# Two graph layers over 5000 nodes: node order, adjacency loads, spills and the last pairs rearranged

**Trace summary.** How to read it: one execution, slowest core, us unless ns; L and a number is a source line. 1 busy time by engine, 2 the same in 40 slices (tenths; PEclk the granted TensorE clock), 3 DMA queues, 4 the chain that set the end, 5 groups by cost and what they waited for, 6 DMA issues and landing times.

```text
span 740.1 us, 17223 instructions
## 1 busy us (share of the span) xinstructions
PE 656.2 (89%) x6527; PEld 574.8 (78%) x6527; DVE 602.9 (81%) x1312; ACT 573.5 (77%) x789; POOL 134.0 (18%) x194
## 2 busy tenths in 40 slices
PE   0689998999899999953778999999999999999994
PEld 0579997998799999942556888888888888888883
DVE  6767675576566876865999999999999999999993
ACT  3798875777587777744888989797979797989793
POOL 3916013435344542001220000000000000000000
PEclk9999998999999999985999999999999999999997
DMA  8999999999999999111004040404060000000000
GB/s 184 109 108 202 199 155 213 110 214 209 121 103 111 112 105 108 23 33 39 0 2 153 2 153 0 153 0 153 0 208 0 14 0 14 4 11 7 7 13 16
DMA packets 36571, 62.28 MB, mean 84 GB/s; under 512 B 9679, under 2 KB 30081, under 8 KB 35236
## 3 DMA queue, kind: packets, MB, share of 16 engines
q0 software_dynamic: 12800, 25.01, 33.8%
q1 hardware_dynamic: 22678, 36.00, 14.2%
q10 hardware_dynamic: 1038, 0.56, 0.3%
HBM read 121.15 MB, written 15.40 MB: 185 GB/s over the span
## 4 chain that ended last, share of the span: by engine, by line
PE 74%; DVE 7%; DMA 7%; issue 4%; ACT 4%; POOL 1%; SPq 1%; another core or an unknown queue 0%; ACTq 0%; DVEq 0%
PE ps L569 43%; PE ps L507 20%; PE ps L491 10%; DMA arena<-in_adj_dram 6%; DVE arena L1074 4%; PE ps L523 1%; ACT mask L685 1%; ACT arena L763 1%; DMA xs<-in_x_dram 1%; ACT arena L637 1%; SPq L324 1%; POOL arena L405 1%; PE ps L516 1%; DVE arena L1087 1%
## 5 line engine op out<-in xcount | busy, mean ns | idle before, releaser
L569 PE MATMUL ps<-arena 128*128 128x258 f16 x3200 | 362.9, 274 | 26.1 <-DVE arena L1087 10.3
L569 PEld LDWEIGHTS ps<-arena 128*128 128x128 bf16 x3200 | 311.3, 98 | 77.7 <-issue 13.6
L1074 DVE SCALAR_TENSOR_TENSOR arena<-arena,mask 128x500 bf16<-128x500 f32 x400 | 282.8, 750 | 0.0
L685 ACT ACTIVATE mask<-ps 128x1000 fp8e5<-128x1000 f32 x200 | 199.0, 1009 | 55.6 <-PE ps L491 54.1
L753 ACT ACTIVATE arena<-arena 128x1000 bf16<-128x1000 bf16 x200 | 198.6, 1037 | 35.2 <-PE ps L569 18.2
L507 PE MATMUL ps<-arena 128*128 128x257 f16 x1600 | 213.4, 276 | 0.5 <-DVE arena L1025 0.2
L1025 DVE TENSOR_SCALAR arena<-mask 128x1000 fp8e5<-128x1000 uint8 x200 | 139.0, 696 | 89.4 <-ACT mask L685 86.6
L507 PEld LDWEIGHTS ps<-arena 128*128 128x128 fp8e5 x1600 | 149.2, 98 | 19.9 <-DVE arena L1025 1.4
L491 PE MATMUL ps<-arena 128*128 128x125 fp8e5 x1400 | 109.2, 223 | 18.6 <-DMA arena<-in_adj_dram 10.4
L405 POOL DMA_DIRECT2D arena<-in_adj_dram x140 | 95.4, 688 | 126.7 <-PE ps L491 115.8
L491 PEld LDWEIGHTS ps<-arena 128*128 128x128 fp8e5 x1400 | 93.9, 100 | 26.5 <-DMA arena<-in_adj_dram 13.1
(11 more groups left out here) (132 smaller groups left out, 310.1 us busy)
## 6 DMA issues: line engine op xcount, KB each, us to landing
mask_spill<-mask SPq DMA_DIRECT2D x5, 2500.0 KB, 13.8
mask<-mask_spill SPq DMA_DIRECT2D x5, 2500.0 KB, 9.1
arena<-in_adj_dram POOLq DMA_DIRECT2D x35, 327.7 KB, 20.6
arena<-in_adj_dram POOLq DMA_DIRECT2D x35, 219.2 KB, 18.1
arena<-f_row SPq DMA_DIRECT2D x10, 250.0 KB, 6.3
xs<-in_x_dram SPq DMA_DIRECT2D x9, 256.0 KB, 6.0
arena<-in_L_gnn_h_dram SPq DMA_DIRECT2D x9, 256.0 KB
out_dram<-xs SPq DMA_DIRECT2D x10, 224.0 KB
```

What stands on the lines that cost most here:

```text
L569: last = nc.tensor.matmul(acc_b[:, t, m, :], src[:, p % 4, j * GW + t * RB:j * GW + t * RB + P], xm[:, k, m].rearrange("p h c -> p (h c)") ...
L685: nc.scalar.activation(mask[:, g % HALF, o * KS:(o + 1) * KS, t * RB:(t + 1) * RB].rearrange("p (b k) c -> p b k c", b=2), banks_of(("octe ...
L1074: last = nc.vector.scalar_tensor_tensor(vbuf[:, p % 4, j * GW:(j + 1) * GW], f1b[:, dsn(q % HALF * GW, GW)], nf2[:, k:k + 1], m, ALU.is_gt ...
```

**Timings so far.**

| what | value |
|---|---|
| median of 3 runs | 740.76 us (738.41 to 740.77) |
| profiled execution | 741.88 us; its span 740.1 us |
| TensorE busy, granted clock of the span | 656.2 us (89%), 0.969 |
| VectorE busy | 602.9 us (81%) |
| ScalarE busy | 573.5 us (77%) |
| line 491, block matmuls | 1,600, mean 223 ns (the page's row of 1,400) |
| hardware queue 1 | 22,678 packets, 36.00 MB, 14.2% of 16 engines' span |
| first block matmul | 22.02 us after the start |
| stage one, its last block matmuls | 317.9 us |

**Reference program.**

```python
h = relu(layernorm(x))                       # x: 5000 x 128, adj: 5000 x 5000 of 0 and 1
A = adj * (y @ y.T)                          # y: one-hot classes, 5000 x 16
A = A / maximum(sum(abs(A), axis=1), 1e-12)
x = x + 0.9 * (A @ h) + 0.1 * h0
h = relu(layernorm(x))
Wh = h @ W                                   # W: 128 x 128
e = leaky_relu(Wh @ a1 + (Wh @ a2).T, 0.2)
att = softmax(where(adj > 0, e, -9e15))      # by row
x = x + relu(att @ Wh)
```

**Patch.** Partition p of group g now holds the four nodes g\*500 + 4p to 4p+3 (before: p, p+125, p+250, p+375 of the group). So x, h0 and the output are moved in one piece of four rows a partition, a unit's adjacency rows are every fourth row of the group, and a block is every fourth column. From the fifth unit on an adjacency row is loaded in one piece with one semaphore. Each spill is issued in four parts of 32 partitions, seven octets apart. The last turn of stage two is written out: TensorE holds its last four pairs and takes them tile by tile, and the rows at the end go in three parts (tiles 0 and 1, tile 2, tile 3), each stored when done.

```diff
-PITCH = N + 8
-CUT = 2 * 2 * GR + 4
+PITCH = N + 16
+CUT = 2 * 2 * GR + 16
-TAIL = (range(0, T - 1), range(T - 1, T))
+TAIL = (range(0, 2), range(2, 3), range(3, 4))
+HELD = 4
+H0_AT = 7
+SPILL_PARTS, SPILL_STEP = 4, 7
...
-        def tiles(src, g, n=T, lo=0, hi=P):
-            return bass.AP(tensor=src.tensor, offset=src.offset + (g * GR + lo) * F,
-                           ap=[[F, hi - lo], [RB * F, n], [1, F]])
+        def tiles(src, g, lo=0, hi=P, t=0, n=T):
+            return bass.AP(tensor=src.tensor, offset=src.offset + (g * GR + T * lo + t) * F,
+                           ap=[[T * F, hi - lo], [F, n], [1, F]])
...
-            for g in range(GROUPS):
-                if 2 <= g + 1 < GROUPS:
-                    sp.wait_ge(blk_v, g * PER)
+            for s in range(STEPS):
+                g, l = s // PER, s % PER
+                if l == 0 and 2 <= g + 1 < GROUPS:
+                    sp.wait_ge(blk_v, s)
...
-                load_tiles(h0buf, h0, g, h0_in)
-                if g < HALF:
-                    sp.wait_ge(mask_set, (g + 1) * PER)
-                    sp.dma_start(spill[g], mask[:, g].rearrange("p k c -> p (k c)").bitcast(U8)
-                                 ).then_inc(spilled[g], 16)
+                if l == H0_AT:
...
+                    load_tiles(h0buf, h0, g, h0_in)
+                d, i = (s - PER) // SPILL_STEP // SPILL_PARTS, (s - PER) // SPILL_STEP % SPILL_PARTS
+                if s >= PER and (s - PER) % SPILL_STEP == 0 and d < HALF:
+                    sp.wait_ge(mask_set, max(s, (d + 1) * PER))
+                    n = P // SPILL_PARTS
+                    sp.dma_start(spill[d][i * n:(i + 1) * n],
+                                 mask[i * n:(i + 1) * n, d].rearrange("p k c -> p (k c)").bitcast(U8)
+                                 ).then_inc(spilled[d], 16)
...
-                c0, c1 = ((0, CUT), (CUT, N))[piece]
                 for lo, hi in ((0, WIDE), (WIDE, RB)):
-                    pool.dma_start(block_of(u)[lo:hi, c0:c1], adj[u * RB + lo:u * RB + hi, c0:c1]
-                                   ).then_inc(landed(u)[0][piece], 16)
+                    rows = bass.AP(tensor=adj.tensor, offset=adj.offset + (u // T * GR + T * lo + u % T) * N + c0,
+                                   ap=[[T * N, hi - lo], [1, c1 - c0]])
+                    pool.dma_start(block_of(u)[lo:hi, c0:c1], rows
+                                   ).then_inc(landed(u)[0] if rest is None else rest, 16)
...
+            for u in range(FIRST):
+                load(u, 0, CUT)
+            for u in range(FIRST):
+                load(u, CUT, N, adj_rest[u])
             for u in range(FIRST, UNITS):
-                load(u, 0)
-                load(u, 1)
+                load(u)
...
-                    c = k // T * GR + k % T * RB
+                    c = k // T * GR + k % T
                     last = nc.tensor.matmul(banks[:, i // 4, i % 4 * RB:(i % 4 + 1) * RB],
-                                            block_of(u)[:, c:c + P], pick[:, g % 2, t * RB:(t + 1) * RB],
+                                            block_of(u)[:, c:c + T * P:T], pick[:, g % 2, t:GR:T],
                                             start=True, stop=True)
...
+            def turn(q, first=False, held=0):
+                for p in range(PAIRS - held):
...
+                if held:
+                    pe.wait_ge(mp_set, q * PAIRS + PAIRS)
+                    pe.wait_ge(mn_set, q * PAIRS + PAIRS)
+                    for t in range(T):
+                        for p in range(PAIRS - held, PAIRS):
+                            last = products(p, t)
+                        last.then_inc(tile_done, 1)
...
-            with pe.Fori(1, GROUPS) as q:
+            with pe.Fori(1, GROUPS - 1) as q:
                 turn(q)
+            turn(GROUPS - 1, held=HELD)
...
-            evacuate(GROUPS - 1)
-            for i, tiles in enumerate(TAIL):
-                edgeless(GROUPS - 1, i, tiles)
-                divide(GROUPS - 1, i, tiles)
+            evacuate(GROUPS - 1, range(0, 3))
+            edgeless(GROUPS - 1, 0, TAIL[0])
+            divide(GROUPS - 1, 0, TAIL[0])
+            evacuate(GROUPS - 1, range(3, T))
...
+            last_sums(0)
+            last_mean(0)
+            last_sums(1)
+            last_result(0)
+            last_mean(1)
+            last_sums(2)
+            last_result(1)
+            last_mean(2)
+            last_result(2)
```

More of the change, by code:

```diff
@@ L183, in graph_layers @@
         beyond = at(10360, SLOTS * PITCH // 4).rearrange("p (s c) -> p s c", s=SLOTS)[:, :, N // 4:PITCH // 4]
-        gbuf = at(16620, 1024, F8).rearrange("p (s k c) -> p s k c", s=4, k=KS)
-        gpad = at(16620, 1024, U8).rearrange("p (n c) -> p n c", c=P)[:, :, RB:P]
-        pick = at(17644, 250, F8).rearrange("p (s c) -> p s c", s=2)
+        gbuf = at(16632, 1024, F8).rearrange("p (s k c) -> p s k c", s=4, k=KS)
+        gpad = at(16632, 1024, U8).rearrange("p (n c) -> p n c", c=P)[:, :, RB:P]
+        pick = at(17656, 250, F8).rearrange("p (s c) -> p s c", s=2)
         za = at(18944, 512 * Z_SLOTS).rearrange("p (s t c) -> p s t c", s=Z_SLOTS, t=T)
@@ L219, in graph_layers @@
         sums = [v.rearrange("p (t c) -> p t c", t=T)
-                for v in (stage[:, 0:T * (F + F1)], at(17894, T * (F + F1)))]
+                for v in (stage[:, 0:T * (F + F1)], at(17906, T * (F + F1)))]
         valid2, valid2h = const[:, 4:5], const[:, 5:6]
@@ L247, in graph_layers @@
         h0_in, h0_added = sem("h0_in"), sem("h0_added")
-        adj_in = [[sem(f"adj_in{i}_{j}") for j in range(2)] for i in range(SLOTS)]
-        once_in = [[sem(f"once_in{i}_{j}") for j in range(2)] for i in range(ONCE)]
+        adj_in = [sem(f"adj_in{i}") for i in range(SLOTS)]
+        adj_rest = [sem(f"adj_rest{u}") for u in range(FIRST)]
+        once_in = [sem(f"once_in{i}") for i in range(ONCE)]
         once_codes = sem("once_codes")
@@ L321, in load_tiles @@
             def load_tiles(dst, src, g, done):
[L323 to L328, removed]
+                hi = P if g < GROUPS - 1 else RB
+                sp.dma_start(dst[0:hi], tiles(src, g, 0, hi)).then_inc(done, 16)
             for g in range(GROUPS):
@@ L333, in _ @@
                 load_tiles(xs[:, g * T:(g + 1) * T, :], x, g, x_in[g])
-            for g in range(GROUPS):
-                if 2 <= g + 1 < GROUPS:
-                    sp.wait_ge(blk_v, g * PER)
+            for s in range(STEPS):
+                g, l = s // PER, s % PER
+                if l == 0 and 2 <= g + 1 < GROUPS:
+                    sp.wait_ge(blk_v, s)
                     sp.dma_start(pick[RB:P, (g + 1) % 2].bitcast(U8),
                                  codes[:, (g + 1) * GR:(g + 2) * GR]).then_inc(pick_in[(g + 1) % 2], 16)
[L340 to L343, removed]
-                load_tiles(h0buf, h0, g, h0_in)
-                if g < HALF:
-                    sp.wait_ge(mask_set, (g + 1) * PER)
-                    sp.dma_start(spill[g], mask[:, g].rearrange("p k c -> p (k c)").bitcast(U8)
-                                 ).then_inc(spilled[g], 16)
+                if l == H0_AT:
+                    if g:
+                        sp.wait_ge(h0_added, g)
+                    else:
+                        sp.wait_ge(h_set, GROUPS)
+                    load_tiles(h0buf, h0, g, h0_in)
[6 more added lines that the diff above has]
+                                 ).then_inc(spilled[d], 16)
             sp.wait_ge(f1t_set, 1)
@@ L365, in _ @@
                     sp.wait_ge(v_set, (q + 1) * PAIRS)
-                    sp.wait_ge(spilled[q], 16)
+                    sp.wait_ge(spilled[q], 16 * SPILL_PARTS)
                     sp.dma_start(mask[:, q].rearrange("p k c -> p (k c)").bitcast(U8), spill[q]).then_inc(reloaded, 16)
@@ L377, in _ @@
                 for d in done:
-                    sp.wait_ge(out_ready, d + (len(TAIL) if d == GROUPS - 1 else 1))
                     g = (d + HALF) % GROUPS
[L380 to L383, removed]
+                    for i, part in enumerate(TAIL if d == GROUPS - 1 else (range(T),)):
+                        sp.wait_ge(out_ready, d + i + 1)
+                        t, n = part[0], len(part)
+                        for lo, hi in ((0, WIDE), (WIDE, RB)):
+                            sp.dma_start(tiles(out, g, lo, hi, t, n), xs[lo:hi, g * T + t:g * T + t + n, :]
+                                         ).then_inc(out_done, 16)
+            sp.wait_ge(out_done, 16 * 2 * (GROUPS - 1 + len(TAIL)))
         @block.gpsimd
@@ L397, in _, with load @@
                                     base=0, pattern=[[-1, RB]], channel_multiplier=1).then_inc(diag_set, 1)
-            def load(u, piece):
-                if u >= SLOTS + ONCE and piece == 0:
+            def load(u, c0=0, c1=N, rest=None):
+                if u >= SLOTS + ONCE:
                     pool.wait_ge(blk_v, LAST[last_in_slot(u)] + 1)
-                c0, c1 = ((0, CUT), (CUT, N))[piece]
```

(79 more changed lines are left out.)

**Estimate beforehand.** The prediction took transfers to bound stage one, with the adjacency queue barely keeping up with TensorE. It summed 740.8 - 6 (stall) - 1.5 (start) - 2 (end) = 731 us, range 722 to 742.

**Outcome.** Change in run time: -1.0%.

The kernel after the change takes 733.23 us (median of 4 runs, 732.71 to 733.48) against 740.76 us before (738.41 to 741.48): a ratio of 0.990, 95% interval 0.988 to 0.992.

What follows compares the result with a forecast made beforehand.

Steps and rivals of the forecast that it cites:

- the stall: Stage one, TensorE's waits in two stretches: 6 of near 11 us would go.
- the start: Beginning of the kernel: 1.5 us gained.
- strided operands: Stage one's 1,600 block matmuls reading fp8 blocks at stride 4: no cost in the sum, 35 us as the strongest counter-case.
- the spread: Spills over a longer stretch of stage one: no fewer bytes, but later units' surplus pays for them, some 2 us.
- the surplus of the adjacency stream: Stage one: a unit's transfer takes 6.25 us, TensorE eats it in about 6.6 us, so the queue barely keeps up.
- Cheaper pieces of x and h0: Transfers in 2 KB instead of 512-byte pieces: 4 us of transfer time saved on x, 5 us on h0.
- whole rows: Adjacency loads: a unit that must have landed whole starts later by up to 2.6 us, once.
- the rival: Block matmuls slowed a tenth by stride-4 reads: 35 us more, 766 us; slower by over 0.5% given 0.16.
- The tail: End of the kernel: 3.6 us less behind TensorE's end, 1.4 us of TensorE idling for held pairs, leaving 2 us.

**Why the prediction was right in its sum and wrong in its terms.**

The forecast was 731 us, in a range of 722 to 742; 733.23 was measured. The sum held by luck: one gain was set too low (the stall, 6 us where 12.2 us went), one had the wrong sign (the start, 1.5 us gained where 1.5 us were lost), and one cost was left out of the sum (strided operands, 4 us).

**Main cause: spreading the spills.** Before, TensorE lost 12.2 us of stage one (against its own pace without waits), nearly all in two stalls. Both began with a wait of 3.7 us for adjacency rows, with octets at half pace behind it. The five spills of 2.5 MB were issued from octet 20 to octet 100 of 200 (an octet is eight block matmuls and the eight products made of them), each as soon as its masks were complete, and the adjacency stream, which needs nearly all of the engines' time, fell behind. With nothing changed in the kernel before but the spills (four parts, seven octets apart, to octet 153) and the place of the h0 loads, whose first four were issued within 0.5 us of before, it took 732.45 us instead of 740.76, and the loss was 2.5 us instead of 12.2. The whole change gives 733.23, so that this part alone accounts for all of the measured gain. A spill issued by SyncE took 13.8 us beside the adjacency stream issued by GpSimd, and the reload of the same 2.5 MB, with hardly any other traffic, 9.1 us. The Trainium skill's page "DMA: Bandwidth & Descriptors", section "Issuing engines are not separate DMA queues", has transfers of all issuing engines interleave on the same 16 engines; these two times agree with it.

**The step that failed first: how much the spread brings.** The forecast let 6 of 11 us of stall go and gave the spread only 2 us, since it "moves no bytes away". Measured, the spread removes 9.7 us with the old order of nodes and 5.3 us with the new one. That bytes are not fewer is true, but 133 octets in place of 80 give the surplus of the adjacency stream longer to pay for them. The forecast also read that surplus too small: it set 6.6 us of TensorE for a unit (five octets of 1.32 us) against 6.25 us of transfer, but twenty octets took 27.87 us, 6.97 us for a unit, as other matmuls stand between. By these numbers, an estimate, 53 more octets (10.6 units) are worth 7.6 us of transfers, not 3.7. This bookkeeping is argued, its effect is what the runs show. The spread also keeps the clock: after a wait of 3.7 us eight block matmuls took 1.02 us instead of 0.60. The timeline of PE in the kernel before:

```profile
120.45 0.60 PE L491 MATMUL ps<-arena 128*128 128x125 fp8e5 x8
120.89 1.05 PE L507 MATMUL ps<-arena 128*128 128x257 f16 x8
125.63 1.02 PE L491 MATMUL ps<-arena 128*128 128x125 fp8e5 x8 [3.70 <-DMA arena<-in_adj_dram]
126.45 1.93 PE L507 MATMUL ps<-arena 128*128 128x257 f16 x8
128.17 1.05 PE L491 MATMUL ps<-arena 128*128 128x125 fp8e5 x8
...
188.12 0.62 PE L491 MATMUL ps<-arena 128*128 128x125 fp8e5 x8 [3.66 <-DMA arena<-in_adj_dram]
...
190.41 1.92 PE L507 MATMUL ps<-arena 128*128 128x257 f16 x8
```

The octets behind the first wait ran at the lower level, 1.2 GHz in place of 2.4 (1.93 against 1.05 us for the same eight matmuls); the two starts shown are 2.54 us apart where 1.32 us is usual. Two such octets add 2.4 us to the 3.7.

**Cheaper pieces of x and h0: most of the 6 us rested on them, and no run shows what they brought.** The terms of the forecast (4 us on x, 5 on h0, 2 for the spread, less 2.6 for whole rows) make 8.4, where 6 + 1.5 = 7.5 went into the sum. Of all engines' time the hardware queue that carries x, h0 and the spills took 7.8 us less, where 9 us were forecast for x and h0. With spills left early the new order of the nodes comes with a loss of 5.3 and 5.6 us instead of 12.2 (two kernels, with whole adjacency rows and with rows in two pieces). But in both TensorE reaches octet 20 some 1.3 us later and is then 3.0 us slower over the next 140 octets, and what it loses so it need not wait for. They reached octet 160 at 259.8 and 260.2 us, only 2.7 and 2.3 us before the 262.5 us of the kernel before. Whether that is the 2 KB pieces or the order in which adjacency rows are fetched was not tried apart. Nor do the gains of the two parts add up: the spread alone took off 8.3 us, the rest of the change alone, with whole early spills, 1.6 us, and both together 7.5 us.

**Whole adjacency rows: no effect.** The forecast charged up to 2.6 us for starting a unit late. With two pieces put back the kernel took 733.28 us, against 733.23. Neither the later start nor the saved packets (12,800 to 7,040) is seen.

**The start: forecast 1.5 us earlier, measured 1.5 us later.** The 2 KB pieces did save transfer time on x (the DMA share between 4 and 12 us fell from a mean of 1.15 to 0.86, 2.3 us of all engines), but the adjacency loads began only 0.3 us earlier (12.98 to 12.66), and the first block matmul does not hang on x. It hangs on the class codes' way through DRAM. Their write was issued at 7.8 us before and 7.9 after, but the reload that waits for it at 13.46 before:

```profile
13.46 0.57 ACTq L617 DMA_DIRECT2D arena<-class_code  x2
...
22.02 1.02 PE L491 MATMUL ps<-arena 128*128 128x125 fp8e5 x8 [6.39 <-DMA arena<-class_code]
```

and at 14.92 after:

```profile
14.92 0.59 ACTq L640 DMA_DIRECT2D arena<-class_code  x2
...
23.91 1.86 PE L499 MATMUL ps<-arena 128*128 128x125 fp8e5 x16 [6.66 <-DMA arena<-class_code]
```

In all eight kernels the reload was issued so: at 13.1 and 13.5 us with 512-byte pieces of x, at 14.7 to 15.1 us with 2 KB pieces. (With 512-byte pieces it is a close race: with the spread spills alone an adjacency row came last, and the first block matmul began at 20.96.) Why that small write lands later was not tried.

**Strided operands: named as the rival, with nine times their price.** The forecast put nothing into the sum for reading fp8 blocks with a stride of four, and 35 us into the rival. Measured, twenty octets take 28.3 us instead of 27.87, 2.8 ns for each of 160 block matmuls, 4 us over the 180 octets from octet 20 on. The trace puts it on the block matmuls: from the first of eight to the first product 0.465 us pass instead of 0.441 (means), from there to the next block matmul 0.88 us as before. Spills and row pieces are not the cause, since the old order with spread spills keeps 27.87 and the new one with each row in two pieces 28.3. With the blocks (stationary) read contiguously, which takes other blocks than the node order asks for in the same amount, only a fifth came back, 0.17 of 0.88 us over forty octets. The rest most likely belongs to the moving operand `pick`, read with the same stride, but it was not run alone, and the pitch of a row in on-chip memory changed as well, from N + 8 to N + 16 bytes. The Trainium skill's page "SBUF — State Buffer", section "Door 1: The DMA port swizzle (why `[64,N]` ≈ `[32,N]`)", lets one stride for free up to 16 elements of a one-byte type. These runs do not quite bear it out: a stride of four cost 0.5 ns a matmul on the stationary operand alone (0.17 us in 320), and up to 2.8 ns with both operands, and the measurement decides.

**The tail: nearly right.** Forecast 2 us (3.6 us less behind TensorE's end, 1.4 us of idling for the held pairs); measured 1.6 us (2.8 and 1.2). The new chain was 7.7 us where 6.9 was summed. ScalarE, in order, divided the first part before it evicted the last tile, at 724.97, 1.2 us after TensorE's end; VectorE began that tile's sums at 726.41, though it was evicted by 725.79.

**The balance.** -12.2 (waits) + 4.0 (strides) + 1.5 (start) - 1.6 (tail) - 0.2 (between the stages) gives -8.5; the spans differ by 8.6. The first two terms lean on each other, as a slower TensorE has less to wait for.

**What to carry to other kernels.**

Where a stream of loads has only a small surplus over what the compute engine eats (here 0.7 us in 6.97 for a unit), schedule every other large transfer over the whole time its data allows, not at the moment the data are ready: here that alone was worth 8.3 us of 741. Two remedies for one stall need not add up (8.3 and 1.6 us apart, 7.5 us together); price the second one on what the first leaves. And a change of layout that makes outer transfers cheaper must be charged for the strides that it puts into the inner loop, however small: 2.8 ns on 1,600 matmuls took back 4 us, more than the 2.5 us of stall that were left to save once the spills were spread.

**What the runs showed of the hardware.**

- With both operands of an fp8 matmul (128 by 128, 125 columns) read at a stride of four bytes, and a row pitch 8 bytes longer, each took 2.8 ns more. Making only the stationary operand contiguous gave back a fifth of it; the other two were not told apart.
- Between 60 and 300 us, waits of TensorE of 1.59 us and less left the granted clock at 1.00 in every row of 15 us; rows with a wait of 2.59 or 2.65 us had 0.89, and those with 3.66 and 3.70 us 0.89 and 0.77.
- Adjacency rows in 12,800 packets or in 7,040 took 34.2% and 33.1% of 16 engines' span, and the same time of the kernel, 733.28 and 733.23 us.
- A shorter stream beside it did not speed up a small write: with x in 2 KB pieces, the reload that waits for the 14.6 KB of class codes was issued at 14.7 to 15.1 us (six kernels), against 13.1 and 13.5 us with x in 512-byte pieces (two).
